# Keys of groups 4 to 7 made ahead of the attention loop instead of inside it

## The chip, the cores and the metric

The kernel runs on all eight cores of one Trainium2 chip. Each core handles one half (128 tokens) of one of the four batch entries and computes the keys and values of all 256 tokens of its batch entry itself, so the cores do not talk to each other. The metric is the device time in microseconds (us) of the slowest core.

## What is computed

One transformer layer: latent attention with 32 query heads in 8 groups of 4, keys and values made from a small latent, then a feed-forward part with shared and routed experts. Only the attention matters here. Cut to that:

```
x = layernorm(hidden)                       # 256 tokens x 512
q = x @ Wq.T                                # 8 groups x (4 heads x 128)
lat = x @ [Wk_down | Wv_down].T, regrouped  # latents, 512 columns
k[g] = lat_k @ Wk_up[g].T                   # one key head of 128 per group g = 0..7
v[g] = lat_v @ Wv_up[g].T
p = softmax(causal(q[g,h] @ k[g].T / sqrt(128)))
out = concat(p @ v[g]) @ Wo.T
x = x + layernorm(out); then the experts in the same manner
```

## The kernel before

Every engine has an instruction list of its own, written out by hand. There is no scheduler: the order of the calls in the code is the order of the engine, and semaphores (`k_done`, `q_done`, `prob_done` and so on) order the engines against each other. The weights stream in through six raw buffers. Each piece is then "cut" into a high part (ScalarE, `cut_hi`) and the rest (VectorE, `cut_lo`), since the large products are made from three products of parts.

Three stages matter. The **head** normalises and turns x, makes the latents, the queries and keys of the first groups and the first half of the values. The **attention loop** has eight passes, i = 0 to 7. In pass i TensorE turns the probabilities of group i (`turn_probs`, into bank pair psT), projects an earlier group's output (`project`, from pass 2 on), makes the scores of group i+1 (`scores`), the attention output of group i (`attend`), the queries of group i+2 (`queries`, psQ), in passes 0 and 1 also a half of the values (`values`, psW), and turns those queries (`turn_queries`, psX). The **experts** follow.

ScalarE copies results out of PSUM: `k_out` the keys into `k_t`, `q_out` and `q_turn_out` the queries, `v_high` the high part of the values, `pT_high` that of the turned probabilities; it also makes the exponentials and `cut_hi`. VectorE makes `row_max`, `normalise_probs`, `v_low`, `pT_low`, `o_low` and `cut_lo`.

Before the change the keys of groups 0 to 3 are made in the head, one group at a time, through the two banks of psT (`early_keys`, `k_out`). Groups 4 and 5 are made in pass 0 and groups 6 and 7 in pass 1 (`late_keys`), two groups at a time in psQ, and copied out as one tile of 512 columns (`late_k_out`). In the code they stand right behind `turn_probs(i)` and so ahead of `scores(i + 1)`. `scores(i + 1)` needs the turned queries of group i+1. In pass 1 ScalarE reaches that copy (`q_turn_out(2)`) only behind `v_high(2)` and two pieces of `cut_hi`.

Of the kernel before, what the change touches and what calls it, by code (L numbers as in the profile page):

```python
# [27 lines left out]
B, S, HID = 4, 256, 512  # L28
OWN, BLOCK = 128, 64
CH = HID // P  # L30
NG, HPG, D = 8, 4, 128
# [71 lines left out]
def build_program(nc, x, mask_in, w_q, w_lat, w_k, w_v, w_o, w_gate, w_gu, w_dn, out):  # L103
    dram = {"q": w_q, "o": w_o, "gu": w_gu, "dn": w_dn, "lat": w_lat, "k": w_k, "v": w_v}

    with ExitStack() as top:
# [17 lines left out]
        def fp(t):  # L124
            return t.bitcast(F32)
# [5 lines left out]
        psQ = top.enter_context(nc.psum_tensor("psQ", [P, 512], F32))  # L131
# [49 lines left out]
        k_t = sb("k_t", [P, NG, S])  # L181
# [28 lines left out]
        k_mm, k_done = sem("k_mm"), sem("k_done")  # L210
# [93 lines left out]
        def _(pe):  # L304
# [42 lines left out]
            def queries(g, chs=range(CH)):  # L347
                if g:

                    pe.wait_ge(q_sb_done, g)  # L350
                if g in (2, 3):

                    pe.wait_ge(k_done, 2 * g + 2)

                pe.wait_ge(xT_hi_done, 1)
                for c in chs:
                    term = (xT_hi[:, c, 0:OWN], xT_lo[:, c, 0:OWN],
                            weights(AT["q", g], slice(c * QUARTER, (c + 1) * QUARTER)))
                    mm = three_each(psQ[:], [term], (xT_lo_done, 1), c == 0, c == CH - 1)
                    if c == CH - 1:  # L360
                        mm.then_inc(q_mm, 1)

            def turn_queries(g):
                pe.wait_ge(q_sb_done, g + 1)
                if g:

                    pe.wait_ge(q_done, g)
                for h in range(HPG):
                    mm = nc.tensor.transpose(psX[:, h * P:(h + 1) * P], q_sb[:, h * D:(h + 1) * D], ident[:])
                mm.then_inc(qT_mm, 1)  # L370
# [14 lines left out]
            def keys(g, bank):  # L385
                for c in range(UPC):
                    at = c * NG * D + g * D
                    mm = nc.tensor.matmul(bank, whole("k", slice(at, at + D)), lat[:, 0, c, :],  # L388
                                          start=c == 0, stop=c == UPC - 1)
                mm.then_inc(k_mm, 1)  # L390

            def early_keys(g):

                latents_ready()
                if g >= 2:
                    pe.wait_ge(k_done, g - 1)
                keys(g, bank_k[g % 2][:, 0:S])

            def late_keys(g):

                pe.wait_ge(q_sb_done, g // 2)
                for j in range(2):
                    keys(g + j, psQ[:, j * S:(j + 1) * S])

            def values(n):

                t, half = n % 2, n // 2
                if n >= 2:

                    pe.wait_ge(v_lo_done, n)  # L410
                for c in range(UPC):
                    at = c * NG * D + half * QUARTER
                    mm = nc.tensor.matmul(bank_v[n], lat[:, 1, c, t * P:(t + 1) * P],  # L413
                                          whole("v", slice(at, at + QUARTER)), start=c == 0, stop=c == UPC - 1)
                mm.then_inc(v_mm, 1)
# [13 lines left out]
            def turn_probs(g):  # L429


                pe.wait_ge(prob_done, 4 * g + 4)
                if g:
                    pe.wait_ge(pT_lo_done, g)
                else:
                    pe.wait_ge(k_done, 4)
                for pair in range(2):
                    to = pair * P
                    nc.tensor.transpose(psT[:, 0, to:to + P], probs[:, pair, 0:P], ident[:])
                    nc.tensor.transpose(psT[:, 0, 2 * P + to:3 * P + to], probs[:, pair, P:2 * P], ident[:])  # L440
                    mm = nc.tensor.transpose(psT[:, 1, to:to + P], probs[:, pair, 2 * P:3 * P], ident[:])
                mm.then_inc(pT_mm, 1)
# [37 lines left out]
            keep_warm(WARM_FIRST)  # L480
            latents()
            queries(0)
            early_keys(0)
            turn_queries(0)
            early_keys(1)
            scores(0)
            early_keys(2)
            early_keys(3)
            queries(1)
            values(0)  # L490
            values(1)
            turn_queries(1)

            for i in range(NG):
                before, behind = PROJECTED[i]
                turn_probs(i)
                if i < 2:
                    late_keys(2 * i + 4)
                for g in before:
                    project(g, (0, 1))  # L500
                if i + 1 < NG:
                    scores(i + 1)
                attend(i)
                if i + 2 < NG:
                    queries(i + 2)
                if i < 2:
                    values(i + 2)
                for g in behind:
                    project(g, (2, 3) if g in before else range(HPG))
                if i + 2 < NG:  # L510
                    turn_queries(i + 2)
# [71 lines left out]
        def _(dve):  # L583
            n_cut, n_stat = [0], [0]

            def cut(n):

                for c, q in PIECES[n_cut[0]:n_cut[0] + n]:
                    n_cut[0] += 1
                    dve.wait_ge(hi_done, n_cut[0])  # L590
                    nc.vector.tensor_tensor(cut_piece(cut_lo, c, q), raw_piece(c, q), fp(cut_piece(cut_hi, c, q)),  # L591
                                            ALU.subtract).then_inc(cut_done, 1)
# [37 lines left out]
            def v_low(n):  # L630
                at = slice(n // 2 * QUARTER, (n // 2 + 1) * QUARTER)
                low(v_hi_done, n + 1, v_lo[:, n % 2, at], bank_v[n], v_hi[:, n % 2, at], v_lo_done)
# [51 lines left out]
            dve.wait_ge(mask_landed, 16)  # L684
            row_max(0)
            normalise_probs(0)
            cut(1)
            v_low(0)
            cut(1)
            v_low(1)  # L690


            for i in range(NG):
# [131 lines left out]
        def _(act):  # L825
            n_cut = [0]

            def copy(dst, src):
                return nc.scalar.activation(dst, src, ACT.Copy)  # L829

            def cut(n):

                for c, q in PIECES[n_cut[0]:n_cut[0] + n]:
                    n_cut[0] += 1
                    act.wait_ge(*landed(c))
                    if RING_AT[c] >= CUT_SLOTS:
                        act.wait_ge(*used_up(CUT[RING_AT[c] - CUT_SLOTS]))
                    copy(cut_piece(cut_hi, c, q), raw_piece(c, q)).then_inc(hi_done, 1)
# [15 lines left out]
            def k_out(g):  # L854
                act.wait_ge(k_mm, g + 1)
                copy(k_t[:, g, :], bank_k[g % 2][:, 0:S]).then_inc(k_done, 1)

            def late_k_out(g):
                act.wait_ge(k_mm, g + 2)
                two = psQ[:].rearrange("p (g k) -> p g k", g=2)  # L860
                copy(k_t[:, g:g + 2, :], two).then_inc(k_done, 2)

            def v_high(n):
                high(v_mm, n + 1, v_hi[:, n % 2, n // 2 * QUARTER:(n // 2 + 1) * QUARTER], bank_v[n], v_hi_done)

            def q_out(g):

                if g:
                    act.wait_ge(qT_mm, g)
                high(q_mm, g + 1, q_sb[:], psQ[:], q_sb_done)  # L870

            def q_turn_out(g):
                act.wait_ge(qT_mm, g + 1)
                if g:

                    act.wait_ge(score_mm, 2 * g)
                copy(q_turned[:], psX[:].rearrange("p (h e q) -> p e h q", h=HPG, e=2)).then_inc(q_done, 1)

            def exponentials(g):
                act.wait_ge(nmax_done, g + 1)  # L880
                for i in range(4):
                    p = probs[:, i // 2, (EARLY, LATE)[i % 2]]
                    nc.scalar.activation(p, p, ACT.Exp, bias=nmax[:, i:i + 1],  # L883
                                         accum_out=rsum[:, i:i + 1]).then_inc(exp_done, 1)
# [24 lines left out]
            cut(2)  # L909
            k_out(2)  # L910
            k_out(3)
            exponentials(0)
            q_out(1)
            cut(1)
            v_high(0)
            cut(1)
            v_high(1)
            q_turn_out(1)


            for i in range(NG):
                todo = pieces_to(TO_CUT[i]) - n_cut[0]
                pT_high(i)
                if i < 2:
                    late_k_out(2 * i + 4)
                cut(min(2, todo))
                if i + 1 < NG:
                    exponentials(i + 1)
                o_high(i)
                if i + 2 < NG:  # L930
                    q_out(i + 2)
                if i < 2:
                    v_high(i + 2)
                cut(todo - min(2, todo))
                if i + 2 < NG:
                    q_turn_out(i + 2)
# [111 lines left out]
```

## Time and profile before

| what | value |
|---|---|
| median of 3 runs (lowest, highest) | 180.67 us (162.85, 180.81) |
| profiled execution, its own time | 163.2 us |
| span of its slowest core (all cores) | 160.3 us (159.0 to 160.3) |
| TensorE busy over the span | 152.0 us, 95% |
| VectorE busy | 135.0 us, 84% |
| ScalarE busy | 114.5 us, 71% |
| busy share of the DMA engines, queue q1 | 68.4% |

The span runs from the first to the last instruction of a core; 2.9 us of the profiled execution's time lie outside it. Busy shares are means over stages with different limits, so the stages are read one by one. The names of TensorE, VectorE, ScalarE and GpSimd in the rows are PE, DVE, ACT and POOL.

### The profile page before, as it was taken

The page shows a single profiled execution, that of the slowest core. Times are in us where ns is not written, and L with a number is a line of the kernel's source. Part 1 is how long each engine was busy: PE and PEld are TensorE (multiplying, and loading weights), DVE is VectorE, ACT ScalarE, POOL GpSimd, SP SyncE. Part 2 cuts the span into 40 slices and gives each one's busy share as a digit, 9 for nine tenths or more (in the row PEclk, how much of TensorE's full clock was granted, in tenths as well). Part 3 has the DMA queues.
Part 4 walks back from the last instruction along what each step waited for, and adds up shares of the span by engine and source line. Part 5 has one row for each costly group of instructions (what it writes and reads, how often), then busy time and mean ns, then how long its engine had stood idle before and what let it go on. Part 6 is the DMA issues. An engine that isn't in the chain of part 4 may idle for free.

```text
span 160.3 us, 2465 instructions; the slowest of 8 cores (159.0 to 160.3 us)
## 1 busy us (share of the span) xinstructions
PE 152.0 (95%) x820; PEld 127.0 (79%) x820; DVE 135.0 (84%) x319; ACT 114.5 (71%) x211; POOL 3.6 (2%) x12
## 2 busy tenths in 40 slices
PE   6899999999999999999999999999999999999980
PEld 6689888498776688888888888796777888888870
DVE  1758809499699799989999899999599999999944
ACT  3157564989697989888897988973555887778600
POOL 1300000000000000000000000011000000000001
PEclk9999999999999999999999999999999999999999
DMA  5799999999966747776777465567308499994001
GB/s 149 208 323 335 319 357 353 329 352 331 360 208 241 260 137 237 251 243 219 235 253 262 133 204 192 163 229 262 135 0 259 150 317 294 317 321 180 0 0 65
DMA packets 6491, 36.81 MB, mean 230 GB/s; under 512 B 848, under 2 KB 1232, under 8 KB 2768
## 3 DMA queue, kind: packets, MB, share of 16 engines
q1 hardware_dynamic: 6336, 36.54, 68.4%
q10 hardware_dynamic: 144, 0.13, 0.2%
q8 instruction: 6, 0.10, 0.2%
q14 instruction: 5, 0.04, 0.1%
HBM read 36.41 MB, written 0.26 MB: 229 GB/s over the span
## 4 chain that ended last, share of the span: by engine, by line
PE 70%; DVE 15%; DMA 6%; ACT 4%; issue 3%; SPq 0%; DVEq 0%; ACTq 0%
DVE cut_lo L591 9%; PE psQ L314 6%; PE psQ L317 6%; PE psQ L313 6%; DMA raw<-w_lat 6%; PE psS L313 5%; PE psS L317 5%; PE psS L314 5%; PE psS L426 4%; PE psW L413 3%; ACT cut_hi L829 3%; PE psS L425 2%; PE psW L313 2%; PE psT L388 2%; PE psW L314 2%
## 5 line engine op out<-in xcount | busy, mean ns | idle before, releaser
L591 DVE TENSOR_TENSOR cut_lo<-raw,cut_hi 128x1024 fp32r<-128x1024 f32 (+1 forms) x68 | 76.2, 1156 | 8.5 <-ACT cut_hi L829 8.4
L829 ACT ACTIVATE cut_hi<-raw 128x1024 fp32r<-128x1024 f32 (+1 forms) x68 | 65.1, 1005 | 3.0 <-DMA raw<-w_lat 1.3
L883 ACT ACTIVATE probs<-probs,nmax 128x128 f32<-128x128 f32 (+1 forms) x32 | 14.2, 445 | 4.8 <-DVE nmax L650 4.7
L313 PE MATMUL psS<-cut_hi,xT_hi 128*128 128x512 f32 x40 | 16.1, 402 | 0.1
L314 PE MATMUL psS<-cut_lo,xT_hi 128*128 128x512 f32 x40 | 15.8, 395 | 0.0
L317 PE MATMUL psS<-cut_hi,xT_lo 128*128 128x512 f32 x40 | 15.5, 396 | 0.0
L313 PE MATMUL psW<-cut_hi,o_hi 128*128 128x512 f32 x32 | 13.2, 411 | 0.4 <-issue 0.4
L313 PE MATMUL psQ<-cut_hi,xT_hi 128*128 128x512 f32 x32 | 12.8, 400 | 0.0
L314 PE MATMUL psQ<-cut_lo,xT_hi 128*128 128x512 f32 x32 | 12.6, 394 | 0.0
L314 PE MATMUL psW<-cut_lo,o_hi 128*128 128x512 f32 x32 | 12.6, 394 | 0.0
L317 PE MATMUL psQ<-cut_hi,xT_lo 128*128 128x512 f32 x32 | 12.6, 394 | 0.0
L334 PE MATMUL psX<-ident 128*128 128x128 f32 x60 | 10.3, 346 | 1.6 <-POOL ident L291 1.6
L829 ACT ACTIVATE hid_hi<-psT 128x256 fp32r<-128x256 f32 x10 | 3.8, 384 | 10.8 <-PE psT L551 10.8
L334 PEld LDWEIGHTS psX<-ident 128*128 128x128 f32 x60 | 10.0, 259 | 1.7 <-POOL ident L291 1.6
L317 PE MATMUL psW<-cut_hi,o_lo 128*128 128x512 f32 x32 | 9.7, 393 | 0.0
L646 DVE CUSTOM_DVE_ANT_0 probs<-psS,mask 128x128 f32<-128x128 f32 (+1 forms) x32 | 9.6, 352 | 0.0
L426 PE MATMUL psS<-k_t,q_turned 128*128 128x256 f32 x32 | 9.6, 380 | 0.0
L317 PEld LDWEIGHTS psS<-cut_hi,xT_lo 128*128 128x128 f32 x40 | 7.4, 188 | 1.9 <-DVE xT_lo L616 0.2
L313 PEld LDWEIGHTS psS<-cut_hi,xT_hi 128*128 128x128 f32 x40 | 7.5, 188 | 1.7 <-ACT xT_hi L829 0.3
L314 PEld LDWEIGHTS psS<-cut_lo,xT_hi 128*128 128x128 f32 x40 | 7.5, 188 | 1.4
L658 DVE TENSOR_SCALAR probs<-probs,rinv 128x128 f32<-128x128 f32 (+1 forms) x32 | 8.1, 315 | 0.3
L616 DVE TENSOR_TENSOR pT_lo<-psT,pT_hi 128x768 fp32r<-128x768 f32 x8 | 7.6, 949 | 0.0
(155 smaller groups left out, 309.3 us busy)
## 6 DMA issues: line engine op xcount, KB each, us to landing
raw<-w_gu SPq DMA_DIRECT2D x10, 1024.0 KB, 6.3
raw<-w_q SPq DMA_DIRECT2D x8, 1024.0 KB, 16.4
raw<-w_o SPq DMA_DIRECT2D x8, 1024.0 KB, 6.7
raw<-w_dn SPq DMA_DIRECT2D x10, 512.0 KB, 6.1
raw<-w_lat SPq DMA_DIRECT2D x1, 1024.0 KB, 8.9
w_k_raw<-w_k SPq DMA_DIRECT2D x1, 1024.0 KB, 13.8
w_v_raw<-w_v SPq DMA_DIRECT2D x1, 1024.0 KB, 18.4
x_own<-x SPq DMA_DIRECT2D x1, 256.0 KB, 3.2
```

The lines of the kernel that those rows point to most:

```text
L313: nc.tensor.matmul(dst, hi_l, hi_r, start=start and n == 0, stop=False)
L314: nc.tensor.matmul(dst, hi_l, lo_r, start=False, stop=False)
L317: mm = nc.tensor.matmul(dst, lo_l, hi_r, start=False, stop=stop and n == len(pairs) - 1)
L334: nc.tensor.matmul(psX[:, 0:P], ident[:], ident[:], start=True, stop=True)
L413: mm = nc.tensor.matmul(bank_v[n], lat[:, 1, c, t * P:(t + 1) * P], whole("v", slice(at, at + QUARTER)), start=c == 0, stop=c == UPC - 1)
L426: nc.tensor.matmul(psS[:, pair, LATE], q_turned[:, 1, heads, :], k_t[:, g, :], start=True, stop=True).then_inc(score_mm, 1)
L591: nc.vector.tensor_tensor(cut_piece(cut_lo, c, q), raw_piece(c, q), fp(cut_piece(cut_hi, c, q)), ALU.subtract).then_inc(cut_done, 1)
L616: nc.vector.tensor_tensor(dst, src, fp(hi), ALU.subtract).then_inc(done, by)
L646: nc.vector.tensor_tensor_reduce(out=probs[:, pair, cols], in0=psS[:, pair, cols], in1=mask[:, cols], scale=float(D) ** -0.5, scalar=-3e38 ...
L658: nc.vector.tensor_scalar(p, p, rinv[:, i:i + 1], None, ALU.mult).then_inc(prob_done, 1)
L829: return nc.scalar.activation(dst, src, ACT.Copy)
L883: nc.scalar.activation(p, p, ACT.Exp, bias=nmax[:, i:i + 1], accum_out=rsum[:, i:i + 1]).then_inc(exp_done, 1)
```

## The change

The keys of groups 4 to 7 are made in the head, each through psT like those of groups 0 to 3, placed between the second queries and the values; ScalarE copies each out with a `k_out` of 256 columns. On ScalarE the copy of the second queries and of group 4's keys now stand ahead of the first exponentials. The second piece of the weights of q2 is cut after the last key copy, on both ScalarE and VectorE. `turn_probs(0)` waits for all eight key copies, since it writes into psT. Two waits of `queries` for key copies fall away.

```diff
@@ TensorE
-                if g in (2, 3):
-
-                    pe.wait_ge(k_done, 2 * g + 2)
-
...
-            def early_keys(g):
+            def keys_of(g):
 
                 latents_ready()
                 if g >= 2:
                     pe.wait_ge(k_done, g - 1)
                 keys(g, bank_k[g % 2][:, 0:S])
-
-            def late_keys(g):
-
-                pe.wait_ge(q_sb_done, g // 2)
-                for j in range(2):
-                    keys(g + j, psQ[:, j * S:(j + 1) * S])
...
                 if g:
                     pe.wait_ge(pT_lo_done, g)
                 else:
-                    pe.wait_ge(k_done, 4)
+                    pe.wait_ge(k_done, NG)
...
-            early_keys(2)
-            early_keys(3)
+            keys_of(2)
+            keys_of(3)
             queries(1)
+            keys_of(4)
             values(0)
+            turn_queries(1)
+            keys_of(5)
             values(1)
-            turn_queries(1)
+            keys_of(6)
+            keys_of(7)
 
             for i in range(NG):
                 before, behind = PROJECTED[i]
                 turn_probs(i)
-                if i < 2:
-                    late_keys(2 * i + 4)
@@ VectorE
             normalise_probs(0)
-            cut(1)
             v_low(0)
             cut(1)
             v_low(1)
+            cut(1)
@@ ScalarE
-            def late_k_out(g):
-                act.wait_ge(k_mm, g + 2)
-                two = psQ[:].rearrange("p (g k) -> p g k", g=2)
-                copy(k_t[:, g:g + 2, :], two).then_inc(k_done, 2)
...
             k_out(3)
+            q_out(1)
+            k_out(4)
             exponentials(0)
-            q_out(1)
-            cut(1)
             v_high(0)
+            q_turn_out(1)
+            k_out(5)
             cut(1)
             v_high(1)
-            q_turn_out(1)
+            k_out(6)
+            k_out(7)
+            cut(1)
...
                 pT_high(i)
-                if i < 2:
-                    late_k_out(2 * i + 4)
```

**TensorE, from the values of the head to the first turned probabilities, before.** psO and psW take the values, psX the turned queries, psT the turned probabilities; L388 is `keys`, an "x2" there one group's keys.

```order
L413 MATMUL psO<-w_v_raw,lat 128x512 x2
L413 MATMUL psW<-w_v_raw,lat 128x512 x2
L369 MATMUL psX<-ident,q_sb 128x128 x4
L439 MATMUL psT<-ident,probs 128x128
L440 MATMUL psT<-ident,probs 128x128
L441 MATMUL psT<-ident,probs 128x128
L439 MATMUL psT<-ident,probs 128x128
L440 MATMUL psT<-ident,probs 128x128
L441 MATMUL psT<-ident,probs 128x128
L388 MATMUL psQ<-lat,w_k_raw 128x256 x4
L425 MATMUL psS<-k_t,q_turned 128x128
```

**The same place now.** `keys` is L384, and one group (the first row) stands right behind the second queries.

```order
L384 MATMUL psT<-lat,w_k_raw 128x256 x2
L403 MATMUL psO<-w_v_raw,lat 128x512 x2
L365 MATMUL psX<-ident,q_sb 128x128 x4
L384 MATMUL psT<-lat,w_k_raw 128x256 x2
L403 MATMUL psW<-w_v_raw,lat 128x512 x2
L384 MATMUL psT<-lat,w_k_raw 128x256 x4
L429 MATMUL psT<-ident,probs 128x128
L430 MATMUL psT<-ident,probs 128x128
L431 MATMUL psT<-ident,probs 128x128
L429 MATMUL psT<-ident,probs 128x128
L430 MATMUL psT<-ident,probs 128x128
L431 MATMUL psT<-ident,probs 128x128
```

Four groups of keys (eight instructions) now stand ahead of `turn_probs(0)`, and the turning of the queries stands between the values.

**ScalarE, from the last of the first exponentials to the first cuts of pass 0, before.**

```order
L883 ACTIVATE probs,rsum<-probs,nmax 128x256
L829 ACTIVATE q_sb<-psQ 128x512
L829 ACTIVATE cut_hi<-raw 128x1024
L829 ACTIVATE v_hi<-psO 128x512
L829 ACTIVATE cut_hi<-raw 128x1024
L829 ACTIVATE v_hi<-psW 128x512
L829 ACTIVATE q_turned<-psX 128x512
L829 ACTIVATE pT_hi<-psT 128x768
L829 ACTIVATE k_t<-psQ 128x512
L829 ACTIVATE cut_hi<-raw 128x1024 x2
```

**The same place now** (the copies of the second queries and of group 4's keys stand ahead of the first exponentials, outside this piece).

```order
L870 ACTIVATE probs,rsum<-probs,nmax 128x256
L821 ACTIVATE v_hi<-psO 128x512
L821 ACTIVATE q_turned<-psX 128x512
L821 ACTIVATE k_t<-psT 128x256
L821 ACTIVATE cut_hi<-raw 128x1024
L821 ACTIVATE v_hi<-psW 128x512
L821 ACTIVATE k_t<-psT 128x256 x2
L821 ACTIVATE cut_hi<-raw 128x1024
L821 ACTIVATE pT_hi<-psT 128x768
L821 ACTIVATE cut_hi<-raw 128x1024 x2
```

The turned queries moved ahead, the last cut moved behind the last key copy, and `pT_hi` stands behind that cut.

**VectorE, from the first normalised probabilities to the rest of the turned probabilities, before.**

```order
L658 TENSOR_SCALAR probs<-probs,rinv 128x256
L591 TENSOR_TENSOR cut_lo<-raw,cut_hi 128x1024
L616 TENSOR_TENSOR v_lo<-psO,v_hi 128x512
L591 TENSOR_TENSOR cut_lo<-raw,cut_hi 128x1024
L616 TENSOR_TENSOR v_lo<-psW,v_hi 128x512
L616 TENSOR_TENSOR pT_lo<-psT,pT_hi 128x768
```

**The same place now.** The first piece of q2 comes behind the first half of the values, the second behind the second half.

```order
L650 TENSOR_SCALAR probs<-probs,rinv 128x256
L608 TENSOR_TENSOR v_lo<-psO,v_hi 128x512
L583 TENSOR_TENSOR cut_lo<-raw,cut_hi 128x1024
L608 TENSOR_TENSOR v_lo<-psW,v_hi 128x512
L583 TENSOR_TENSOR cut_lo<-raw,cut_hi 128x1024
L608 TENSOR_TENSOR pT_lo<-psT,pT_hi 128x768
```

The piece just ahead of `pT_lo` now depends on a cut that ScalarE makes behind all key copies.

**TensorE in pass 1, from the last turned probabilities to the scores of group 2, before.**

```order
L440 MATMUL psT<-ident,probs 128x128
L441 MATMUL psT<-ident,probs 128x128
L388 MATMUL psQ<-lat,w_k_raw 128x256 x4
L425 MATMUL psS<-k_t,q_turned 128x128
L426 MATMUL psS<-k_t,q_turned 128x256
```

**The same place now.**

```order
L430 MATMUL psT<-ident,probs 128x128
L431 MATMUL psT<-ident,probs 128x128
L415 MATMUL psS<-k_t,q_turned 128x128
L416 MATMUL psS<-k_t,q_turned 128x256
L415 MATMUL psS<-k_t,q_turned 128x128
```

The scores follow the turned probabilities with nothing between them.

## Rows read from the trace of the kernel before

**Rows 1.** Spans and granted clock of the cores; core 4 is the slowest.

```profile
core 4: 160.3 us, clock 1.000
```

**Rows 2.** Core 4 by stage: PE, PEld, DVE, ACT, POOL busy us, clock, DMA, GB/s.

```profile
26.00:36.00 10.00, 10.00 (x46) 7.22 (x45) 7.77 (x24) 7.59 (x18) 0.00 (x0) 1.00 1.01 343
88.00:109.00 21.00, 20.61 (x114) 17.28 (x113) 20.26 (x40) 17.77 (x28) 0.55 (x1) 1.00 0.55 181
```

**Rows 3.** Who TensorE waited for between 24 and 88 us.

```profile
PE psW L313 <- issue: 0.4, 1, 0.4
PE psS L425 <- ACT q_turned L829: 0.2, 1, 0.2
```

**Rows 4.** Chain that ended last, core 4: start, length, what it ran through.

```profile
24.30 1.73 PE psT L388 x8
...
28.83 1.72 PE psO L413 x4
...
32.26 0.44 PE psX L369 x4
...
33.35 1.73 PE psQ L388 x8
35.08 0.22 PE psS L425 x2
...
36.39 0.23 PE psO L456
...
37.44 0.23 PE psQ L313
...
40.23 1.73 PE psW L413 x4
...
42.48 1.99 ACT cut_hi L829 x2
44.47 0.49 ACT q_turned L829
...
45.01 0.49 PE psS L425 x2
```

**Rows 5.** Timeline of ScalarE, core 4: start, length, engine, instruction.

```profile
26.06 0.39 ACT L829 ACTIVATE k_t<-psT 128x256 f32<-128x256 f32 x1 [0.48 <-PE psT L388]
28.14 0.40 ACT L883 ACTIVATE probs<-probs,nmax 128x128 f32<-128x128 f32 x1 [1.69 <-DVE nmax L650]
...
29.91 0.57 ACT L829 ACTIVATE q_sb<-psQ 128x512 f32<-128x512 f32 x1
30.39 1.04 ACT L829 ACTIVATE cut_hi<-raw 128x1024 fp32r<-128x1024 f32 x1
```

**Rows 6.** Timeline of VectorE, core 4.

```profile
30.26 1.01 DVE L658 TENSOR_SCALAR probs<-probs,rinv 128x128 f32<-128x128 f32 x4
...
33.21 1.21 DVE L591 TENSOR_TENSOR cut_lo<-raw,cut_hi 128x1024 fp32r<-128x1024 f32 x1
...
34.95 0.94 DVE L616 TENSOR_TENSOR pT_lo<-psT,pT_hi 128x768 fp32r<-128x768 f32 x1
...
37.11 0.17 DVE L650 TENSOR_SCALAR nmax<-smax 128x4 f32<-128x4 f32 x1
```

**Rows 7.** Chain that ended last, at the end of the loop.

```profile
88.28 1.06 ACT cut_hi L829
...
89.37 2.36 DVE cut_lo L591 x2
```

**Rows 8.** DMA issues on the queue of SyncE.

```profile
34.45 0.33 SPq L271 DMA_DIRECT2D raw<-w_o  x1
```

**Rows 9.** Core 5 at its end, clock ahead of the DMA share.

```profile
154.00:156.00 2.00, 1.48 (x13) 1.27 (x11) 0.88 (x3) 0.00 (x0) 0.00 (x0) 1.00 0.00 0
156.00:158.00 2.00, 0.00 (x0) 0.00 (x0) 1.94 (x6) 0.00 (x0) 0.55 (x1) 0.92 0.00 0
158.00:160.00 2.00, 0.00 (x0) 0.00 (x0) 0.00 (x0) 0.00 (x0) 0.00 (x0) 0.50 0.38 131
```

More of the change, by code:

```diff
@@ L482, in _ @@
             queries(0)
-            early_keys(0)
+            keys_of(0)
             turn_queries(0)
-            early_keys(1)
+            keys_of(1)
             scores(0)
-            early_keys(2)
-            early_keys(3)
+            keys_of(2)
+            keys_of(3)
             queries(1)
+            keys_of(4)
             values(0)
+            turn_queries(1)
+            keys_of(5)
             values(1)
-            turn_queries(1)
+            keys_of(6)
+            keys_of(7)
             for i in range(NG):
```

## The prediction, made before the changed kernel ran

> **What bounds the kernel now.** I read the spans of the cores first, then the busy time by stage, then who TensorE waits for, then the chain that ended last, and around the change the timelines of ScalarE and VectorE. The slowest core is core 4, 160.3 us at full clock [rows 1]; the profiled execution took 163.2, so 2.9 lie outside the span.
>
> The reader should see three things. First, TensorE is busy in all 10.00 us from 26 to 36 [rows 2], and from 24 to 88 us it waits only twice, 0.4 and 0.2 us [rows 3]. Up to 88 us every microsecond that TensorE loses moves all that follows, and no more than 0.6 us is there to be won. Second, at 88 the chain goes over to VectorE: `cut_hi` starts at 88.28 on ScalarE once the queries of group 7 are copied out, and `cut_lo` follows at 89.37 [rows 7]. VectorE is busy 20.26 of the 21 us from 88 to 109 [rows 2], so that stage absorbs nothing: it begins when TensorE's last queries are done and runs without a gap. A delay at 88 goes through to the end. Third, in pass 1 the chain leaves TensorE for ScalarE: the values end at 41.96 (40.23 plus 1.73), then come two pieces of `cut_hi` from 42.48, `q_turned` at 44.47, and only then the scores of group 2 at 45.01 [rows 4]. The late keys stand in TensorE's list inside that stretch, and yet TensorE waits 0.2 us for `q_turned` [rows 3].
>
> **What is added to the head.** Keys cost 1.73 us for two groups (the lines with x8, at 24.30 and 33.35 [rows 4]), 0.87 for one. Four groups put 3.46 us on TensorE ahead of `turn_probs(0)`. Written on from 28.83, where the second queries end: keys 4 to 29.7, values 0 (1.72) to 31.4, turning the queries (0.44 [rows 4]) to 31.85, keys 5 to 32.7, values 1 to 34.4, keys 6 to 35.3, keys 7 to 36.17. I see no wait between these. Keys 6 need the copy of keys 4 and keys 7 that of keys 5. On ScalarE the copy of the second queries starts at 28.9 instead of 29.91, the copy of keys 4 follows at 29.75, the exponentials (1.77, from 28.14 to 29.91 [rows 5]) run from 30.05 to 31.8, then v_hi and q_turned, each at 0.48 (29.91 to 30.39 [rows 5]), so the copy of keys 5 is done by 33.2, two microseconds ahead of its user.
>
> Exponentials 1.9 us later cost nothing by themselves: the normalising on VectorE (0.2 for the reciprocal and 1.01 [rows 6]) ends near 33.1, and `turn_probs(0)` can't start before 36.2 now. That cover is the work of the four key groups.
>
> **First new wait, 0.5 us.** `turn_probs(0)` waits for the copy of keys 7. The same step is in the trace: keys 3 end at 26.03 (24.30 plus 1.73 [rows 4]) and their copy runs from 26.06 for 0.39 [rows 5]. With 0.06 for the way back (`q_turned` ends at 44.96, the scores start at 45.01 [rows 4]) TensorE stands from 36.17 to 36.65. Nothing is queued on TensorE that could run meanwhile. Bounds 0.4 and 0.6.
>
> **Second new wait, 0.36 us.** The second piece of q2 is cut behind the last key copy. On ScalarE that piece starts at 36.5 and takes 1.04 [rows 5], to 37.54. VectorE, idle until then, cuts from 37.57 to 38.70 (1.21 [rows 6], of which the last 0.08 overlaps the next instruction), and only then makes the rest of the turned probabilities, 0.94 [rows 6], to 39.64. The high part is a shorter copy than that piece and ready before. TensorE: `turn_probs(0)` 0.65 (from 32.70 to 33.35 [rows 4]) to 37.3; the scores follow at once, since the queries of group 1 were copied by 32.8, and take 1.31 (35.08 to 36.39 [rows 4]) to 38.6; the first four products of `attend(0)` take 0.70 (36.39 to 37.44 is 1.05, of which the last two are a third) to 39.32; then it waits to 39.7. Before, that rest began at 34.95 [rows 6] and was in nobody's way. Bounds: nothing, if ScalarE and VectorE gain 0.36 on my figures, and 1.5, if one further piece (1.13) gets in between.
>
> **Pass 0.** TensorE starts the queries of group 2 at 40.03 where it started at 37.44 [rows 4], so it is 2.6 late. This checks: 3.46 of keys in the head, less 1.73 that left pass 0, plus 0.5 and 0.36.
>
> **Pass 1 gives nothing back.** This is the largest term. The two late key groups (1.73) leave, but the scores of group 2 wait for `q_turned`, which hangs on the values, `v_high(2)` and two pieces of `cut_hi`. Nothing in the change shortens that chain: 41.96 to 45.01 is 3.05 us as before. TensorE has 0.44 and 0.65 to put into it and idles for 1.96. ScalarE must be free when the values end: nmax of group 1 comes at 39.57 plus 1.29 (35.82, the end of the piece at 34.95 less overlap, to 37.11 [rows 6]) plus 0.17, that is 41.0; exponentials to 42.8, two copies to 43.8, values at 44.6. That leaves 0.8 us of slack. So the scores of group 2 start at 47.6, still 2.6 late. The bounds of this term are 1.73, if the chain holds, and 0, if ScalarE reached `q_turned` 1.73 earlier.
>
> **The small edits.** The two waits of `queries` for key copies go; neither was one of the two waits of [rows 3], so nothing. ScalarE copies 256 columns four times instead of 512 twice, 0.3 us more in all, in stretches where it waits for TensorE. Pass 1 frees 0.5 us of ScalarE behind `q_turned`, where it next waits for VectorE's nmax. Pieces of q2 are cut some 4 us later, so the raw buffer that got its `w_o` chunk at 34.45 [rows 8] gets it at 38.8; that chunk is first cut in pass 2, which is later than the 45.01 of [rows 4] on either kernel. From pass 2 on both kernels do the same in the same order.
>
> **The sum.** 3.46 less 1.73 (pass 0) less nothing (pass 1), plus 0.5, plus 0.36: 2.6 us. Span 162.9, execution 163.2 plus 2.6: **165.8 us**, 1.6% slower. The profiled execution stands 0.2% above the lowest of the three runs (162.85). The median, 180.67, is 17.5 above; the trace, at full clock, shows nothing of that, and the forecast is for an execution like the profiled one.
>
> **Rivals.** (1) *The keys' time in pass 1 comes back.* ScalarE would have to reach `q_turned` of group 2 earlier. For it: ScalarE has one copy less in pass 0. Against it: the two cut pieces stand ahead of `q_turned` and start from the values, as the chain shows [rows 4]. Then 0.86 remains: 164.1. (2) *No loss, or a gain.* The new order hides both waits and the 0.6 us of [rows 3] go as well: at most 162.6. Against it: the wait of 0.4 stands behind the values of pass 1, which do not move. A gain over 2% would need time that TensorE doesn't have. (3) *VectorE falls behind and takes ScalarE with it.* Place: nmax of group 1, ahead of the exponentials and `v_high(2)`. Each microsecond that VectorE is later than my 39.64 is added to the second wait in full, and beyond 0.8 us against TensorE the copy of the values is late too. One more piece of 1.13 gives 166.9, over 2%. It decides from 0.6 us on. (4) *The granted clock falls.* Place: the idle 1.96 us in pass 1, shortly after waits of 0.5 and 0.36. It is the case on the other side: from the moment at which the gap is long enough, the products of that pass run at 1.2 instead of 2.4 GHz. On core 5 the last product ends at 155.48 and the granted clock is 0.92 over 156 to 158 and 0.50 after [rows 9], so it fell about 2.4 us after TensorE stopped; 1.96 is less, but not by much, and eight cores each have a try. Price: from the scores to the end of the next queries is 5.15 us of work (35.08 to 40.23 [rows 4]); if all of it ran at half rate, 5.15 more, if none, 0; the middle gives 168.4.
>
> The Trainium skill, "TensorE: Matmul & The Clock Gate", section "A second HAM failure mode: psum-queue depth-cycling", says that short idles between groups of matmuls, coming often enough, let the clock swing between its halves. That speaks against this change, which puts three idles into 11 us. By that rule the time would be that of rival (4), by the rows that of the sum. No row of the loop before shows it either way, as TensorE hardly idles there.
>
> **How the numbers follow.** Forecast 0.70 (165.0 to 166.6 with the bounds of the waits and 0.3% between executions). Rival 1: 0.08. Rival 2: 0.06, half of it for a gain over 2% by something that I don't see. Rival 3: 0.08. Rival 4: 0.08. Two per cent, about what a measurement of this kernel can tell from no change, is 3.3 us: slower counts from 166.5. That takes rival 4, 0.05 of rival 3 and 0.04 from the upper end of the forecast: 0.17. Faster 0.03, same 0.80. The range 164.0 to 167.4 takes in rival 1 and a full piece on the second wait with its spread, and leaves out rivals 2 and 4 and some of 3, 0.17 in all.
>
> **What would show it.** Right: in the list of who TensorE waits for, psT (`turn_probs`) on k_t for about 0.5, the last products of psO on pT_lo for about 0.4, and psS on q_turned for about 2.0 instead of 0.2; the scores of group 2 start at 47.6, the cut behind the last queries starts at 90.9 instead of 88.28, and from there the two traces are the same, shifted. Wrong: a wait on q_turned below 1.5 (rival 1), waits of TensorE in pass 0 or 1 that I don't name, a granted clock under 1.00 between 45 and 60 (rival 4), or a VectorE stage at 88 that is shorter than before.

## The result, and the profile after

The changed kernel is slower: the ratio of its time to that of the kernel before is **1.0254, 95% interval 1.0216 to 1.0292**. Its three undisturbed executions took 166.55, 167.21 and 167.37 us against 162.60, 162.85 and 162.88 before; the medians over six executions each, 175.25 and 171.69, mix in executions in which cores of a die ran at a mean clock near 0.83, which both kernels show, and the ratio leaves those out, as everything below leaves out such executions and, within one, such cores.

The profiled execution took 167.37 us. First its cores, span and mean granted clock, where [rows 1] showed the slowest core before.

```profile
core 0: 162.0 us, clock 1.000
core 1: 162.6 us, clock 0.997
core 2: 164.0 us, clock 0.988
core 3: 162.3 us, clock 1.000
core 4: 164.5 us, clock 0.990
core 5: 161.8 us, clock 1.000
core 6: 162.1 us, clock 1.000
core 7: 164.8 us, clock 0.988
```

The cores fall into two groups. Five end at 161.8 to 162.6, three (2, 4 and 7) at 164.0 to 164.8 with a clock near 0.99. Before, all eight lay between 159.0 and 160.3. The forecast describes the first group; the second sets the time.

Who TensorE waited for between 24 and 92 us on core 7, against [rows 3]:

```profile
PE psS L415 <- ACT q_turned L821: 2.0, 1, 2.0
PE psT L429 <- ACT k_t L821: 0.6, 1, 0.6
PE psW L313 <- issue: 0.4, 1, 0.4
```

The two large waits are those that the prediction named for `k_t` and `q_turned`; the one for `pT_lo` is too short for this list. The chain that ended last, core 7 (start, length, what it ran through), answers to [rows 4]:

```profile
34.33 1.74 PE psT L384 x8
...
36.09 0.38 ACT k_t L821
36.48 0.95 ACT cut_hi L821
...
37.46 1.23 DVE cut_lo L583
38.68 0.88 DVE pT_lo L608
...
39.60 0.62 PE psO L451 x2
40.22 0.23 PE psQ L313
...
43.01 1.73 PE psW L403 x4
...
47.25 0.50 ACT q_turned L821
...
47.79 0.59 PE psS L415 x2
48.38 0.85 PE psS L416 x2
49.23 0.43 PE psS L415 x2
49.66 0.85 PE psS L416 x2
50.51 0.43 PE psO L446
```

Read it as two new detours. The first runs from the copy of keys 7 over the second cut of q2 to `pT_lo`, exactly the one written out in the prediction. The second is pass 1, and at its end stands what the forecast did not have: from 48.38 the score products take 0.85 and 0.43 and the first product of `attend` 0.43, where before they take 0.43, 0.22 and 0.23 ([rows 4] has the 0.22 and the 0.23). Core 3, in the same place and the same execution, has the normal lengths:

```profile
46.94 0.49 PE psS L415 x2
47.42 0.43 PE psS L416 x2
47.86 0.22 PE psS L415 x2
...
48.51 0.24 PE psO L446
```

The windows of the two cores (columns as in [rows 2]: the clock is the third number from the end) say why. Core 7:

```profile
44.00:48.00 4.00, 2.02 (x13) 1.37 (x12) 3.23 (x6) 3.24 (x5) 0.00 (x0) 1.00 0.63 199
48.00:52.00 4.00, 4.00 (x15) 3.41 (x15) 3.53 (x14) 2.89 (x6) 0.00 (x0) 0.57 0.50 141
52.00:56.00 4.00, 4.00 (x17) 2.74 (x16) 3.36 (x8) 2.38 (x8) 0.00 (x0) 1.00 0.76 242
```

Core 3:

```profile
44.00:48.00 4.00, 2.03 (x16) 1.74 (x15) 3.23 (x5) 4.00 (x6) 0.00 (x0) 1.00 0.62 238
48.00:52.00 4.00, 4.00 (x21) 3.32 (x20) 3.96 (x14) 3.40 (x11) 0.00 (x0) 1.00 0.76 250
```

Both idled for the same two microseconds in 44 to 48. On core 7 the granted clock in the next window is 0.57, that is, mostly 1.2 GHz, and TensorE gets through 15 instructions in 4 us of being busy; on core 3 it is 1.00 and TensorE gets through 21. That is rival (4).

**The measure for what follows.** ScalarE copies the queries of each group once (`q_sb`), so the starts of these copies cut the loop into steps on every core alike. These are the copies of groups 2 and 3, on core 3 and then on core 7.

```profile
42.31 0.57 ACT L821 ACTIVATE q_sb<-psQ 128x512 f32<-128x512 f32 x1
52.46 0.60 ACT L821 ACTIVATE q_sb<-psQ 128x512 f32<-128x512 f32 x1
...
43.17 0.58 ACT L821 ACTIVATE q_sb<-psQ 128x512 f32<-128x512 f32 x1
54.94 0.60 ACT L821 ACTIVATE q_sb<-psQ 128x512 f32<-128x512 f32 x1 [1.15 <-PE psQ L317]
```

The step of pass 1 is thus 10.15 on core 3 and 11.77 on core 7. All steps, in us, from the profiled executions (cores of one row agree within 0.04, but for the first step of core 5 after, 8.27):

| copy of queries to copy of queries | 0 to 1 | 1 to 2 | 2 to 3 | 3 to 4 | 4 to 7 | sum |
|---|---|---|---|---|---|---|
| before, all eight cores | 9.19 | 10.41 | 10.21 | 10.20 | 27.06 | 67.06 |
| after, cores 0, 1, 3, 5, 6 | 8.20 | 14.33 | 10.15 | 10.20 | 27.06 | 69.94 |
| after, cores 2, 4, 7 | 8.20 | 14.33 | 11.75 | 10.20 | 27.06 | 71.54 |

From the last of these copies to the start of the feed-forward part is 19.33 us on both kernels, and the part after it has the same length too. So everything behind 88 us is only shifted. The loss is 2.88 us on every core and 1.6 more on three of eight; 4.48 together, against 4.5 in the span of the slowest core (160.3 to 164.8).

### The profile page after: what moved, and what is told of

It is laid out like the page before. It is cut to its first block, busy times and chain, and to the rows that moved or that the text cites. A ratio compares the mean times of both kernels' runs of the same rounds, so it can differ in the third digit from the quotient of the medians.

```text
span 164.5 us, 2469 instructions; the slowest of 8 cores (161.8 to 164.8 us)
## 1 busy us (share of the span) xinstructions
PE 152.9 (93%) x820; PEld 127.1 (77%) x820; DVE 135.0 (82%) x319; ACT 114.9 (70%) x213; POOL 3.6 (2%) x12
## 4 chain that ended last, share of the span: by engine, by line
PE 69%; DVE 16%; DMA 5%; ACT 4%; issue 3%; SPq 0%; DVEq 0%; ACTq 0%
DVE cut_lo L583 9%; PE psQ L313 6%; PE psQ L314 6%; PE psQ L317 6%; PE psS L313 5%; DMA raw<-w_lat 5%; PE psS L317 5%; PE psS L314 5%; PE psT L384 4%; PE psS L416 3%; ACT cut_hi L821 3%; PE psW L403 3%; PE psW L313 2%; PE psS L415 2%; PE psW L314 2%
## 5 line engine op out<-in xcount | busy, mean ns | idle before, releaser
L334 PE MATMUL psX<-ident 128*128 128x128 f32 x60 | 9.2, 321 | 1.6 <-POOL ident L291 1.6
L334 PEld LDWEIGHTS psX<-ident 128*128 128x128 f32 x60 | 8.8, 233 | 1.6 <-POOL ident L291 1.6
L821 ACT ACTIVATE q_sb<-psQ 128x512 f32<-128x512 f32 x8 | 4.8, 595 | 7.6 <-PE psQ L317 7.6
L415 PEld LDWEIGHTS psS<-k_t,q_turned 128*128 128x128 f32 x32 | 5.7, 189 | 3.6 <-ACT q_turned L821 2.8
```

The costliest lines, as they stand in the source:

```text
L334: nc.tensor.matmul(psX[:, 0:P], ident[:], ident[:], start=True, stop=True)
L415: nc.tensor.matmul(psS[:, pair, EARLY], q_turned[:, 0, heads, :], k_t[:, g, 0:P], start=True, stop=True)
```

## The experiments

Sums in this section are the time from the copy of the first queries to that of the last, 67.06 before and 69.94 or 71.54 after.

**Is it the gap?** `e1_fill` gives TensorE small products in it that nobody reads.

```diff
                 turn_probs(i)
+                if i == 1:
+                    for _ in range(15):
+                        nc.tensor.matmul(psQ[:, 0:P], ident[:], ident[:], start=True, stop=True)
```

> The changed kernel with 15 unused matmuls (identity by identity, into psQ, about 0.12 us each, 1.8 us in all) on TensorE between turn_probs(1) and scores(2), inside the 1.98 us in which it stands idle there. Theory A, the idle stretch of pass 1 lets the granted clock fall on some cores: the clock stays at 1.00 on every core between 40 and 60 us, the scores of group 2 still start near 47.8, all spans lie between 161.8 and 162.9, and the ratio to the kernel before is 1.016 to 1.018 where the change has 1.025. Rival B, the fall comes from the two shorter waits of pass 0 or from the head: the clock still falls on two to four cores near 48 us and the ratio stays at 1.025. Rival C, the clock has no part in it: same ratio, 1.025, at clock 1.00.

Measured: 165.99 and 166.16 us, the granted clock 1.00 from 40 to 60 us on all eight cores, all spans between 163.3 and 164.2. I had the filler too long: each of these products ran as two instructions of 0.117, 3.51 us in all, so it overran the gap, and the sum is 71.03 on every core (the step of pass 1 is 11.25). The clock half of the expectation holds, the time half says little. So it was run again with 8 products.

> The changed kernel with 8 unused matmuls on TensorE between turn_probs(1) and scores(2). Each is two passes of 0.117 us (the 15 of the earlier run took 3.35 us and overran the idle stretch by 1.1), so 1.87 us in all, which just fits. Theory A, the idle stretch lets the clock fall: from the copy of the first queries to that of the last on ScalarE 69.9 us on all eight cores, where the change has 69.9 on five and 71.5 on three, granted clock 1.00 from 40 to 60 us, slowest span 162.3 to 163.3, ratio 1.017 to 1.019. Rival, other cause: some cores keep 71.5, ratio 1.025.

The timeline of TensorE on core 4, then who it waited for (core 3):

```profile
45.00 1.95 PE L493 MATMUL psQ<-ident 128*128 128x128 f32 x16
```

```profile
...
PE psS L415 <- ACT q_turned L824: 0.2, 1, 0.2
```

Here the filler fits: TensorE is given 1.95 us of useless work, the gap shrinks from 2.0 to 0.2, the sum is 69.93 on all eight cores and the granted clock 1.00 from 44 to 52 on all of them. The four executions took 165.09, 165.06, 164.94 and 166.36, ratio 1.0129 (1.0035 to 1.0224). Work that helps nobody takes the ratio from 1.0254 to 1.0129, some 2 us of 163, which the trace puts at 1.6 (71.54 to 69.93). That is the part of the loss that the clock takes. The two intervals just touch, and in the execution of 166.36 one core stands at 164.5 with a clock of 0.986, of which there is no trace; so the evidence is the trace of all eight cores, and the timed runs only agree with it.

`e11_fill4` puts in half of it, so that 1.1 us of the gap are left.

> The same with 4 matmuls, 0.94 us of filling, so that about 1.0 us stays idle. If only a long stretch lets the clock fall, all eight cores stay at 1.00 and at 69.9 to 70.0 us between the copies; if any waits of about a microsecond do, one or more cores show 71 us or more.

In its profiled execution cores 0, 1, 6 and 7 can be read. On these TensorE waits 1.1 us for `q_turned`, the granted clock is 1.00 from 46 to 50, the sum 69.92. Two executions took 165.68 and 166.34, ratio 1.0169 (1.0035 to 1.0302). Four cores are few where about half fall with the whole gap (below), so this is evidence against a fall at 1.1 us, not proof. In the execution of 165.68 all eight cores lie between 162.4 and 163.2 with a clock of 0.991 or more, so by the spans none of those fell either.

`e10_fill_turns` fills the gap with 17 transposes instead of products.

```diff
+                    for _ in range(17):
+                        nc.tensor.transpose(psQ[:, 0:P], ident[:], ident[:])
```

> The changed kernel with the idle stretch of pass 1 filled by 17 unused transposes (0.11 us each, 1.87 in all) instead of 8 matmuls. If the clock falls because TensorE stands still, all cores stay at 1.00 and at 69.9 us between the copies. If turning through the array does not keep the clock up as products do, some cores fall as with the change, 71.5 us.

```profile
45.35 2.02 PE L493 MATMUL psQ<-ident 128*128 128x128 f32 x17
```

Sum 69.93 on all eight cores, clock 1.00 from 44 to 52 on all eight, ratio 1.013 (1.0095 to 1.0164). The interval lies below that of the change (1.0216 to 1.0292). Transposes do here what products do.

**Is it the gap alone, or the change around it?** `e2_skip67` makes that gap in the kernel before: TensorE leaves out keys 6 and 7, so that groups 6 and 7 work with wrong keys. ScalarE still makes that copy, but without waiting for them; nothing else moves.

```diff
-                if i < 2:
-                    late_keys(2 * i + 4)
+                if i == 0:
+                    late_keys(4)
...
```

> The kernel before with the keys of groups 6 and 7 left out on TensorE (ScalarE still copies psQ into k_t, so its work is unchanged; groups 6 and 7 attend with wrong keys). 1.73 us of work less in pass 1. Theory: the scores of group 2 hang on the copy of the turned queries, so that nothing comes back: scores(2) still start at 45.0, TensorE idles 1.9 to 2.0 us there, cores at full clock have the spans of before (159.0 to 160.3), and on some cores the clock falls behind the idle stretch and adds 1.6 to 2.0 us, ratio 1.010 to 1.013. Rival: the time comes back, spans 1.7 us shorter, ratio 0.99, clock 1.00.

Core 3, who TensorE waited for; then the window of 44 to 48 on core 3 and on core 5, behind the gap:

```profile
PE psS L425 <- ACT q_turned L829: 2.0, 1, 2.0
```

```profile
44.00:48.00 4.00, 3.76 (x20) 3.30 (x21) 3.97 (x15) 3.89 (x8) 0.00 (x0) 1.00 0.92 307
...
44.00:48.00 4.00, 4.00 (x15) 3.35 (x14) 3.64 (x14) 3.48 (x9) 0.00 (x0) 0.59 1.01 356
```

This one kernel answers two questions. TensorE has 1.73 us less to do, and on cores 0, 1, 3 and 4 the sum is 67.06 as before: the step of pass 1 stays at 10.21. **Pass 1 gives nothing back**, as forecast. And on cores 2 and 5 the clock falls behind the gap (0.67 and 0.59 in this window) and the step is 11.78 and 11.82, 1.6 longer, with no other wait near it. The one whole execution that can be compared took 164.72 us against 162.89 beside it: the kernel before with less work is slower. So neither the three idles together nor the keys in the head are needed for it; the 2 us gap alone is enough.

**The 2.88 us, taken apart.** `e6_q_out_first` makes one part of the change alone, in the kernel before.

```diff
-            exponentials(0)
             q_out(1)
+            exponentials(0)
             cut(1)
```

> The kernel before with one part of the change alone: ScalarE copies the second queries ahead of the first exponentials. Theory: the exponentials start 1.2 us later, the normalised probabilities are there at 32.4 when TensorE wants them at 32.7, so 67.0 to 67.2 us between the copies of the first and last queries, ratio 1.000 within its interval. Rival: TensorE waits for prob_done or for pT_lo, 67.4 or more.

Sum 67.15 on all cores, 163.65 and 163.14 us, no new wait of TensorE in the list. The second part of the change as it was described, queries copied ahead of exponentials, costs 0.09 us, too little for the timed runs to show.

`e3_keys67_back` is the changed kernel with keys 6 and 7 back in pass 1, in psQ.

```diff
             values(1)
-            keys_of(6)
-            keys_of(7)
...
                 turn_probs(i)
+                if i == 1:
+                    late_keys(6)
```

> The changed kernel with the keys of groups 6 and 7 back in pass 1 through psQ as before, keys 4 and 5 in the head. Theory: the late keys fill the idle stretch of pass 1 again (wait on q_turned 0.2 to 0.3), the wait on the copy of keys 7 is gone, the wait of attend(0) on the rest of the turned probabilities grows to about 0.95, since the second piece of q2 is cut behind the values; spans 1.0 us over before at clock 1.00, ratio 1.006. Rival, the head costs its own beside the waits: 1.010 to 1.016.

The waits (core 0), and the two places in the timeline of TensorE where the products of `attend(0)` follow a wait:

```profile
PE psO L460 <- DVE pT_lo L617: 0.5, 1, 0.5
...
PE psO L455 <- ACT pT_hi L830: 0.4, 1, 0.4
PE psS L424 <- ACT q_turned L830: 0.2, 1, 0.2
```

```profile
36.47 0.50 PE L455 MATMUL psO<-pT_hi,v_hi 128*128 128x512 f32 x1 [0.37 <-ACT pT_hi L830]
...
37.89 0.62 PE L460 MATMUL psO<-pT_lo,v_hi 128*128 128x512 f32 x2 [0.46 <-DVE pT_lo L617]
```

Sum 68.41 on all eight cores, +1.35 where I expected +0.95; two executions at 164.71 and 164.41, some 1% above the 162.89 beside them. The gap is gone (0.2) and so is the fall of the clock. What I had too small is what follows a wait. In a dense stream the records of two products overlap, so each adds only the time from the end of the one ahead to its own end: 0.23 for the first product of `attend`, 0.35 for its last two. Behind a wait nothing overlaps and they add their whole records, 0.50 and 0.62, which is 0.27 more each time. With the waits of 0.37 and 0.46 that makes 1.37. Of the 2.88 us of the changed kernel 1.53 are thus tied to keys 6 and 7 in the head. The other 1.35 stay without them: they come with keys 4 and 5 in the head and with the cut of q2, which the change put in front of `pT_low(0)`; no run parts these two.

`e5_cut_first` moves that cut back ahead of the last two key copies on ScalarE, in the changed kernel.

```diff
+            cut(1)
             k_out(6)
             k_out(7)
-            cut(1)
```

> The changed kernel with the second piece of q2 cut ahead of the copies of keys 6 and 7 on ScalarE instead of behind them. Theory: the rest of the turned probabilities is ready before attend(0) wants it, so that the wait of 0.31 us and the 0.27 us that the last products take longer after it both go: 69.3 to 69.4 us between the copies of the first and last queries on cores at full clock (69.94 with the change); the copy of keys 7 and the wait of turn_probs(0) stay, and so does the idle stretch of pass 1 with the clock falling on some cores (71.0). Rival: the later copy of keys 6 puts off keys 7 or turn_probs(0) and nothing is won.

The wait for `pT_lo` is gone from the list; TensorE, core 4:

```profile
38.12 0.27 PE L447 MATMUL psO<-pT_hi,v_lo 128*128 128x256 f32 x1
38.28 0.62 PE L451 MATMUL psO<-pT_lo,v_hi 128*128 128x512 f32 x2
```

Sum 69.67 on cores 4, 6 and 7 (69.82 on core 0), so 0.26 saved where I expected 0.58. The 0.58 was too much to expect: in the changed kernel the last two products end 0.75 us after the product ahead of them (39.47 to 40.22 on core 7), in a dense stream 0.35, so the detour cost 0.40. Here they end 0.51 after it (38.39 to 38.90), still 0.16 more than in the stream, though TensorE is not idle in between. On cores 1, 2, 3 and 5 the sum is 71.3 and the clock falls, on core 5 like this:

```profile
46.00:48.00 2.00, 0.36 (x2) 0.36 (x3) 1.81 (x2) 2.00 (x4) 0.00 (x0) 0.97 0.96 303
48.00:50.00 2.00, 2.00 (x9) 1.73 (x7) 1.98 (x7) 2.00 (x3) 0.00 (x0) 0.50 0.27 111
```

167.12, 166.68 and 167.06 us, ratio 1.0226 (1.0161 to 1.0292): mending the head takes 0.24 us off the step of pass 0 (14.09 against 14.33) on every core, fallen or not, which is less than the timed runs can tell, and the fall behind the gap stays.

**Can the chain of pass 1 be shortened?** `e4_qturn_first` puts the copy of the turned queries of group 2 ahead of the two cuts, in the changed kernel.

```diff
                 if i < 2:
                     v_high(i + 2)
+                if i == 0:
+                    q_turn_out(i + 2)
                 cut(todo - min(2, todo))
-                if i + 2 < NG:
+                if i and i + 2 < NG:
                     q_turn_out(i + 2)
```

> The changed kernel with ScalarE's copy of the turned queries of group 2 ahead of the two pieces of cut_hi at the end of pass 0 instead of behind them; nothing else. Theory: the scores of group 2 start 1.7 us earlier relative to the values, the idle stretch is 0.2 to 0.3 us, the clock does not fall, spans 0.9 to 1.0 us over before, ratio 1.006. Rival: the two pieces cut 0.5 us later put off VectorE and through it pass 1, so that only 1.2 us come back: 1.009.

```profile
PE psO L446 <- ACT pT_hi L821: 1.0, 1, 1.0
PE psO L451 <- DVE pT_lo L608: 0.7, 1, 0.7
PE psT L429 <- ACT k_t L821: 0.6, 1, 0.6
...
```

The wait for `q_turned` goes and two others take its place, since `pT_high(1)` stands behind the same two cuts. The sum is 70.24, 0.3 worse than 69.94. Splitting the gap in two (1.0 and 0.7, the scores between them) kept the clock up on all eight cores of the profiled execution, which took 166.27; another took 168.19, with two cores at 165.1 and 165.3 and a clock of 0.982, and was not profiled.

The same move in the kernel before (`e9_before_qturn`), as a candidate for a better version:

> The kernel before with ScalarE's copy of the turned queries of group 2 ahead of the two pieces of cut_hi at the end of pass 0. There TensorE waits 0.24 us for that copy behind the late keys. Theory: that wait and the slower first product behind it go, and the copy of the turned probabilities ends where it ended before, still ahead of its user: 66.7 to 66.8 us between the copies of the first and the last queries on ScalarE, where before has 67.06; ratio 0.998, too little for the timed runs to tell but plain in the trace. Rival: the cuts, 0.5 us later, make attend(1) wait for the rest of the turned probabilities: 67.1 or more.

```profile
PE psO L461 <- DVE pT_lo L616: 0.6, 1, 0.6
...
```

The 0.2 for `q_turned` becomes 0.6 for `pT_lo`; the sum is 67.38, ratio 1.0036 (1.0009 to 1.0062). It does not beat the kernel before, and nothing else that ran does.

## Why the prediction was wrong

**The keys in the head, right.** Keys 6 and 7 take 1.74 in one piece, and the four groups stand there without a wait between them. From the copy of the first queries to that of group 2's it is 2.93 us more than before (22.53 against 19.60), where 2.6 was forecast; the difference is in what follows the two new waits.

**The two new waits, right in place; the products behind them, too short.** TensorE stands 0.56 for the copy of keys 7, against 0.5. The timeline of core 7:

```profile
36.62 0.30 PE L429 MATMUL psT<-ident,probs 128*128 128x128 f32 x1 [0.56 <-ACT k_t L821]
...
39.20 0.27 PE L447 MATMUL psO<-pT_hi,v_lo 128*128 128x256 f32 x1
```

The first product behind that wait adds its whole 0.30, where in the stream it adds 0.11, so `turn_probs(0)` takes 0.19 more than the 0.65 of the forecast. That eats up half of the second wait: TensorE is idle from 39.47 to 39.60, 0.13 where I had 0.36. And then I let the last two products follow at 0.35, as in this line of the chain before:

```profile
37.09 0.35 PE psO L461 x2
```

They took 0.62. These 0.27 are why the undisturbed cores lose 2.88 and not 2.6: 1.73 of keys (3.46 less the 1.73 of pass 0), 0.56 and 0.19, 0.13 and 0.27 make 2.88. [rows 4] had the term: the first two score products take 0.22 at 35.08, in the stream, and 0.49 at 45.01, behind the wait for `q_turned`, again 0.27 more. That `cut(1)` sits in this path is shown by `e5_cut_first`, that a product behind a wait costs more than the wait by `e3_keys67_back` and `e5_cut_first` alike.

**Pass 1 gives nothing back, right.** The wait for `q_turned` is 1.98 against 1.96, the scores of group 2 start at 47.79 on core 7 against 47.6, and `e2_skip67` shows the step unmoved by 1.73 us less work.

**The small edits and the stretch from 88 us, right.** `e6_q_out_first` prices the reordered copies at 0.09; from the last queries on, both traces are the same, shifted.

**The clock behind the gap of pass 1, wrong, and this decided it.** This is the step that failed: the sum has no term for the clock, rival (4) got a chance of 0.08, and on three of eight cores the term was 1.6 us. The working has the fact that should have raised it: "eight cores each have a try". The time is that of the slowest core, so what counts is not whether a core falls but whether none does. By the spans (163.6 to 165.0 with a mean clock of 0.987 to 0.990, against 161.8 to 162.7 with 0.996 or more) the fall met 20 of the 40 cores that can be read in the six executions of the changed kernel, between two and six in each; in the profiled execution this sign and the trace agree on all eight cores. If each core fell half of the time on its own, all eight would hold in one of 256 executions; none of six was without a fall. Even at one core in ten, more than half of the executions would have had one (1 less 0.9 to the eighth power is 0.57).

My only row on it, [rows 9], showed a fall after a longer idle at the end of the kernel, and I read "1.96 is less" as a reason against. The row was misread: a clock of 0.92 over 156 to 158, between the two levels 1.00 and 0.50, puts the fall at about 157.7, 2.2 us after the last product and not 2.4. And it did not bear on the question, since the fall need not come while TensorE is idle. In all nine falls in the kept traces (the changed kernel, `e2_skip67`, `e5_cut_first`) the clock went down 0.3 to 1.1 us after TensorE had started again, on core 7 at about 48.0 where the scores start at 47.79.

**The price of rival (4), too high by 1.0.** I took the middle of 0 and 5.15, 2.6. On core 7 the products run at 1.2 GHz from about 48.0 to 51.5: 0.85, 0.43, 0.85, 0.43, 0.43 and 0.21 are 3.20 us for work that takes 1.6. So the fall cost 1.6 (1.57 to 1.64 by the steps), on each core on which it was seen in three different kernels (the changed one, `e2_skip67`, `e5_cut_first`). Had I given the rival its measured price, it would have stood at 167.4 on my sum. That the measured 167.37 lies just inside the range of 164.0 to 167.4 is luck: its upper end was made for one more piece on the second wait (rival 3), which did not happen, and the range was meant to leave rival (4) out. A loss of more than two per cent, which the ratio of 1.0254 is, had a chance of 0.17.

**The sum again.** The slowest core loses 2.88 and 1.6, its span grows by 4.5; the profiled execution took 167.37, that is 163.2 and 4.2. Of the 1.6 us between 165.8 and 167.37, then, 0.3 are products behind waits and 1.6 the clock, less 0.3 that this execution had less outside the span (2.6 against 2.9). The Trainium skill, "TensorE: Matmul & The Clock Gate", section "A second HAM failure mode: psum-queue depth-cycling", says that short idles between groups of products, when they come often, make the clock swing between its two levels. The trace agrees in that the clock went down and came back in a loop that is otherwise dense (0.57 in 48 to 52, 1.00 after); it differs in that one idle was enough (`e2_skip67`), and that five of the eight cores of the same execution did not fall.

**What stays open.** Why, in one execution, cores 2, 4 and 7 fall and five others with the same 2 us gap do not: the steps of the loop up to the gap are the same on all eight within 0.1 us, and no run was made on that. Whether 1.1 us of idle can ever bring a fall: four cores with a trace showed none, and eight more by their spans.

## What to carry to other kernels

Work that stands in the shadow of another engine's chain is not there to be moved: the two key groups filled a wait that exists with or without them, and taking them out bought only idle time (0 us), while putting them elsewhere cost their full 1.73. When a change opens a gap of microseconds on TensorE, give the fall of the clock behind it a price (half of the time that products then run at 1.2 GHz, here 1.6 us) and a chance over all cores, since the slowest one sets the time. And behind each new wait count the first products longer than in a dense stream (here 0.19 to 0.27 us); one short wait in the trace of the kernel before is enough to read that term from.

## What the runs showed of the hardware

- A granted clock that fell behind an idle of 1.98 us, on three of eight cores of one execution and on about half of all by the spans. It fell not in the idle but 0.3 to 1.1 us after TensorE had started again. In the profile of the kernel before, TensorE had no gap above 0.4 us between 24 and 88, and the clock was 1.00.
- Useless work can be faster than none: eight products that nobody reads took the changed kernel's ratio from 1.0254 to 1.0129, and 17 transposes did the same (1.013).
- Two products of 512 columns added 0.62 us behind a wait where they add 0.35 in a dense stream, and 0.51 where their input came too late for the stream though TensorE was not idle (`e5_cut_first`).
